# Feed-forward bias summed on GpSimd in place of TensorE, two norms scaled on ScalarE, steps in a new order

## The chip, the cores and the metric

The kernel runs on all 8 cores of one Trainium2 chip. Each core works alone on its share, and there is no exchange between them. The time is device microseconds of the slowest core, as a median of several runs.

## What is computed

Two layers on x of 2 x 1024 x 256 (batch, tokens, width) with a context of 2 x 64 x 256. What matters of the reference:

```python
x = x + _L0_xattn_ref(_layernorm(x, axis=-1), ctx_1024, ...)   # windowed cross attention, 8 heads
x = x + _L0_ffn_ref(_layernorm(x, axis=-1), L0_ffn_W1, L0_ffn_b1, L0_ffn_W2, L0_ffn_b2)
x = x + _L1_xattn_ref(_layernorm(x, axis=-1), ctx_1024, ctx_1024, ...)   # sigmoid attention, 16 heads
x = x + _L1_ffn_ref(_layernorm(x, axis=-1), ...)   # soft mixture of slots: softmax over 1024 slots, gelu, softmax
# in _L0_ffn_ref, for each of 8 groups of 256 tokens, with weights of its own:
h1 = jnp.einsum('gmh,goh->gmo', xg, W1) + b1[:, None, :]
h2 = jnp.einsum('gmo,gho->gmh', h1, W2) + b2[:, None, :]
```

There is no nonlinearity between the two products of the first feed-forward, so the kernel multiplies the weights first: h2 = x (W1 W2) + (b1 W2 + b2). The vector b1 W2 + b2 is the bias that the change is about.

## The kernel before, in words

A core has one batch row of 1024 tokens, as 8 tiles of 128, in four groups of 256 tokens, and runs the first three sublayers for all four groups; from the last sublayer's query side it returns only its own group of 256. The tokens of a group are normed four times: A before the first attention, B before the feed-forward, C before the second attention, D before the slots. A norm is stats and aggr on VectorE (L614, L622), rstd on GpSimd (L395 adds epsilon, L397 raises to the power -0.5; for D only L397), normed on VectorE (L640: subtract the mean, multiply), xT on TensorE (L869: four transposes into bank 0 or 1 by turns), xT_out on ScalarE and VectorE (a rounded part hi, L448, and the rest lo, L604). Most products are made of three matmuls of such parts (L286 to L288).

The work is written as one list of steps, ORDER. A step is a name with indices, and a name may stand for work on several engines. Every engine runs through the list and takes the steps that it knows, in the list's order: each engine's queue is strictly in order and nothing is chosen while the kernel runs. Semaphores tie the engines together. The loads are such steps too (ld_ names, on SyncE's queue).

The first feed-forward: ld_w.g.k loads part k of 4 (512 KB, W1 and W2 rows together) of group g's weights into one of three buffers w12r (L324; from group 3 on it waits for the reader of the buffer). fuse.g.k multiplies W1 W2 of this part into bank 5 (L1007, in single fp32 passes). csplit.g rounds the sum into c_hi and c_lo. xT.Z.g is the bias block on TensorE (function bias): eight products of b1z, which holds b1 in one column of 32 and zeros else, with W2, at four column positions of the array (L883), and one for b2 (L885, with z0, whose first row is b2). Each column group sums over the 128 rows, and the result is rounded to z_hi and z_lo (xT_out.Z.g). ffn.g multiplies the normed tokens by c and adds ones x z_lo and ones x z_hi (L1024, L1025), which sums z over the 128 partitions for every token; it waits for both c_lo and z_lo. Its residual gives x_ready of C.

Of the other steps, l1_keys (L946) multiplies the context by the second attention's key weights and needs ld_kv1; attend.g adds the first attention; se_scale on GpSimd (L402 to L410) scales the slot embeddings and needs squares (ScalarE, L507) of them; heads_v_lo (L419) and wqo_lo (L423) on GpSimd are lo parts of weights; normed_out.D.g there (L415) is xn_lo; own_sum (L432 to L436) sums weights near the end.

## Time and profile before

| | us |
|---|---|
| median of 3 runs | 221.96 (221.67 to 222.34) |
| the profiled execution, whole | 220.08 |
| its span on the slowest core (core 7) | 218.3 |
| spans of the eight cores | 216.4 to 218.3 |
| TensorE busy (matmuls) | 208.8 |
| VectorE, ScalarE, GpSimd busy | 126.8, 99.0, 42.4 |

The profile shows one execution. TensorE's busy time is that of pipelined matmuls, so neighbouring matmuls overlap in it, and how long a step takes is better read from one start to the next. Lines like L1007 are those of the kernel printed above. The clock granted to TensorE was full in all stretches. The weights and all inputs, 16 MB, are loaded mostly in the first 50 us.

### The profile page before, as it was taken

The page shows a single profiled execution, that of the slowest core. Times are in us where ns is not written, and L with a number is a line of the kernel's source. Part 1 is how long each engine was busy: PE and PEld are TensorE (multiplying, and loading weights), DVE is VectorE, ACT ScalarE, POOL GpSimd, SP SyncE. Part 2 cuts the span into 40 slices and gives each one's busy share as a digit, 9 for nine tenths or more (in the row PEclk, how much of TensorE's full clock was granted, in tenths as well). Part 3 has the DMA queues.
Part 4 walks back from the last instruction along what each step waited for, and adds up shares of the span by engine and source line. Part 5 has one row for each costly group of instructions (what it writes and reads, how often), then busy time and mean ns, then how long its engine had stood idle before and what let it go on. Part 6 is the DMA issues. An engine that isn't in the chain of part 4 may idle for free.

```text
span 218.3 us, 4111 instructions; the slowest of 8 cores (216.4 to 218.3 us)
## 1 busy us (share of the span) xinstructions
PE 208.8 (96%) x1664; PEld 189.8 (87%) x1664; DVE 126.8 (58%) x270; ACT 99.0 (45%) x173; POOL 42.4 (19%) x55
## 2 busy tenths in 40 slices
...
DMA packets 4772, 16.74 MB, mean 77 GB/s; under 512 B 529, under 2 KB 913, under 8 KB 4370
## 3 DMA queue, kind: packets, MB, share of 16 engines
q1 hardware_dynamic: 4754, 16.49, 24.0%
q8 instruction: 13, 0.21, 0.4%
...
HBM read 16.23 MB, written 0.26 MB: 76 GB/s over the span
## 4 chain that ended last, share of the span: by engine, by line
PE 79%; DMA 7%; DVE 4%; ACT 3%; SPq 3%; issue 1%; POOL 0%; DVEq 0%
PE psum L286 18%; PE psum L288 17%; PE psum L287 17%; PE psum L1007 11%; DMA w12r<-in_fw 7%; PE psum L869 3%; PE psum L1054 3%; PE psum L1120 2%; PE psum L883 2%; PE psum L1070 1%; ACT ef L540 1%; DVE o_lo L604 1%; PE psum L965 1%; SPq L327 1%; PE psum L885 1%
## 5 line engine op out<-in xcount | busy, mean ns | idle before, releaser
L1007 PE MATMUL psum<-w12r 128*128 128x256 f32 x128 | 30.7, 384 | 1.1 <-DMA w12r<-in_fw 1.1
L1007 PEld LDWEIGHTS psum<-w12r 128*128 128x128 f32 x128 | 23.2, 190 | 4.5 <-DMA w12r<-in_fw 1.3
L286 PE MATMUL psum<-slT_lo,w_hi 128*128 128x256 f32 x64 | 18.3, 287 | 0.0
L286 PE MATMUL psum<-e_lo,xn_hi 128*128 128x256 f32 x64 | 18.3, 287 | 0.0
L286 PE MATMUL psum<-w_lo,h_hi 128*128 128x256 f32 x64 | 18.3, 286 | 0.0
L288 PE MATMUL psum<-w_hi,h_hi 128*128 128x256 f32 x64 | 18.1, 283 | 0.0
L287 PE MATMUL psum<-w_hi,h_lo 128*128 128x256 f32 x64 | 18.1, 283 | 0.0
L287 PE MATMUL psum<-e_hi,xn_lo 128*128 128x256 f32 x64 | 18.1, 283 | 0.0
L288 PE MATMUL psum<-e_hi,xn_hi 128*128 128x256 f32 x64 | 18.1, 283 | 0.0
L288 PE MATMUL psum<-slT_hi,w_hi 128*128 128x256 f32 x64 | 18.1, 283 | 0.0
L287 PE MATMUL psum<-slT_hi,w_lo 128*128 128x256 f32 x64 | 18.1, 283 | 0.0
L614 DVE BATCH_NORM_STATS2 small<-xs 128x6 f32<-128x256 f32 x32 | 11.8, 415 | 10.0 <-DMA xs<-in_x 9.9
L570 ACT ACTIVATE hf<-psum 128x512 f32<-128x512 f32 x16 | 9.6, 597 | 17.4 <-PE psum L288 17.3
L800 DVE CAST h_hi<-hf 128x512 fp32r<-128x512 f32 x16 | 7.2, 448 | 15.0 <-ACT hf L570 14.2
L286 PE MATMUL psum<-xTD_lo,se_hi 128*128 128x256 f32 (+1 forms) x44 | 15.3, 349 | 0.1
L397 POOL TENSOR_TENSOR small<-small 128x2 f32<-128x2 f32 x16 | 11.4, 715 | 20.7 <-DVE small L631 19.7
L287 PE MATMUL psum<-xTD_hi,se_lo 128*128 128x256 f32 (+1 forms) x44 | 14.6, 332 | 0.0
L288 PE MATMUL psum<-xTD_hi,se_hi 128*128 128x256 f32 (+1 forms) x44 | 14.6, 332 | 0.0
L395 POOL TENSOR_SCALAR small<-small 128x2 f32<-128x2 f32 x12 | 2.7, 226 | 53.6 <-DVE small L622 53.6
L540 ACT ACTIVATE ef<-psum,small 128x1024 f32<-128x1024 f32 x8 | 8.9, 1117 | 8.9 <-DVE small L777 8.9
L427 POOL TENSOR_TENSOR w_lo<-w_f,w_hi 128x512 fp32r<-128x512 f32 x4 | 5.2, 1292 | 39.4 <-ACT w_hi L448 39.3
L286 PEld LDWEIGHTS psum<-e_lo,xn_hi 128*128 128x128 f32 x64 | 12.3, 192 | 0.1
...
## 6 DMA issues: line engine op xcount, KB each, us to landing
...
```

The lines of the kernel that those rows point to most:

```text
L286: nc.tensor.matmul(outp, lhs[0], rhs[1], start=start, stop=False, skip_group_check=True)
L287: nc.tensor.matmul(outp, lhs[1], rhs[0], start=False, stop=False, skip_group_check=True)
L288: return nc.tensor.matmul(outp, lhs[0], rhs[0], start=False, stop=stop, skip_group_check=True)
L397: g_.tensor_tensor(sc["rs" + ch], sc["ve" + ch], sc["mhalf"][:, 0:2], ALU.pow).then_inc(rs_ready[ch], 1)
L427: g_.tensor_tensor(quarters(w2_lo, i), quarters(w2_f, i), f(quarters(w2_hi, i)), ALU.subtract).then_inc(w2_lod, 1)
L540: a_.activation(ef[m % 3][:, :], pair(("L", m)), ACT.Exp, bias=sc["ncol"][:, m:m + 1], accum_out=sc["zcol"][:, m:m + 1]).then_inc(l_exp, 1)
L570: a_.activation(hf[j % 2][:, :], bank[4 + j % 2], ACT.Gelu).then_inc(g_act, 1)
L614: v_.bn_stats(sc["bn" + ch][:, 6 * u:6 * u + 6], xs[:, (2 * g + u) * D:(2 * g + u + 1) * D]).then_inc(bn_done[ch], 1)
L800: v_.tensor_copy(h_hi[j][:, :], hf[j % 2][:, :]).then_inc(g_hi, 1)
L869: last = nc.tensor.transpose(xT_bank(ch, g)[:, k * GT + u * P:k * GT + (u + 1) * P], lnx[ch][:, u * D + k * P:u * D + (k + 1) * P], ident)
L1007: last = mm(bank[5][:, m * D:(m + 1) * D], w12r[g % WBUFS][:, w1c + m * P:w1c + (m + 1) * P], w12r[g % WBUFS][:, w2c:w2c + D], start=c == ...
L1054: last = mm(bank[6 + i][:, ct * GT:(ct + 1) * GT], keys[rows, ct * P:(ct + 1) * P], q[g % 2][rows, ct * GT:(ct + 1) * GT], start=n == 0, s ...
```

## The change

The bias block leaves TensorE. In its place GpSimd multiplies W2 of each part by b1, row by row (bias.g.k, prod has 8 x 256 columns), adds the eight pieces and z0 in four steps (bias_sum.g.0 the first of them, bias_sum.g.1 the other three), and leaves z of 128 x 256, which is not yet summed over the partitions; ffn's product with ones does that as before. zsplit.g rounds it: z_hi on ScalarE, z_lo on GpSimd. The buffers of w12r are free for group 3 when fuse and the product of group 0 have read them. For norms A and B, VectorE makes only -mean x rstd (offset, two numbers per row) and ScalarE scales the tokens with it (Identity with scale and bias); C and D stay on VectorE. rstd signals twice in these two, so one wait counts 2 g + 2. The squares of se_scale are written elsewhere. The list of steps is ordered anew.

```diff
                 if g >= WBUFS:
                     sp.wait_ge(w_used, 4 * (g - WBUFS) + k + 1)
-                    sp.wait_ge(xT_psum, XT_TURN["Z", g - WBUFS] + 1)
+                    sp.wait_ge(z_prod, 4 * (g - WBUFS) + k + 1)
                 sp.dma_start(w12r[g % WBUFS][:, part], fw[g, k]).then_inc(in_w[g % WBUFS][k], 16)
 
...
             g_.memset(z0[:, :], 0.0).then_inc(consts, 1)
             g_.memset(sc["mhalf"], -0.5).then_inc(consts, 1)
-            g_.memset(b1z[:, :], 0.0).then_inc(consts, 1)
-            pool.wait_ge(consts, 5)
+            pool.wait_ge(consts, 4)
+
+            def bias(g, k):
+
+                w2k = w12r[g % WBUFS][:, (4 * k + 2) * D:(4 * k + 4) * D]
+                pool.wait_ge(in_pack, 16)
+                pool.wait_ge(in_w[g % WBUFS][k], 16 * (g // WBUFS + 1))
+                if k == 0 and g >= 1:
+                    pool.wait_ge(z_step, 4 * g)
+                pair_of = lambda t: t.rearrange("p (c n) -> p c n", c=2)
+                g_.tensor_tensor(pair_of(prod[:, 2 * k * D:2 * (k + 1) * D]), pair_of(w2k), packs["b1"][:, g * OC + 2 * k:g * OC + 2 * k + 2].unsqueeze(2).to_broadcast([P, 2, D]),
+                                 ALU.mult).then_inc(z_prod, 1)
+
+            def bias_sum(g, i):
+
+                if i == 0:
+                    pool.wait_ge(z_prod, 4 * g + 4)
+                    g_.tensor_tensor(prod[:, 0:4 * D], prod[:, 0:4 * D], prod[:, 4 * D:8 * D], ALU.add).then_inc(z_step, 1)
+                    return
+                pool.wait_ge(z_step, 4 * g + 1)
+                g_.tensor_tensor(prod[:, 0:2 * D], prod[:, 0:2 * D], prod[:, 2 * D:4 * D], ALU.add).then_inc(z_step, 1)
+                pool.wait_ge(z_step, 4 * g + 2)
+                g_.tensor_tensor(prod[:, 0:D], prod[:, 0:D], prod[:, D:2 * D], ALU.add).then_inc(z_step, 1)
+                pool.wait_ge(z_step, 4 * g + 3)
+                pool.wait_ge(in_b2, 16)
+                if g >= 2:
+                    pool.wait_ge(z_lod, g - 1)
+                g_.tensor_tensor(z[g % 2][:, :], prod[:, 0:D], z0[:, g * D:(g + 1) * D], ALU.add).then_inc(z_step, 1)
 
...
+            def zsplit(g):
+                pool.wait_ge(z_hid, g + 1)
+                g_.tensor_tensor(z_lo[g % 2][:, :], z[g % 2][:, :], f(z_hi[g % 2][:, :]), ALU.subtract).then_inc(z_lod, 1)
 
...
-                if ch == "Z":
-                    if g >= 2:
-                        act.wait_ge(b_out, g - 1)
-                    copy(z_hi[g % 2][:, :], xT_bank(ch, g)[:, 0:D], xT_hid)
-                    return
...
+            def zsplit(g):
+                if g >= 2:
+                    act.wait_ge(b_out, g - 1)
+                act.wait_ge(z_step, 4 * g + 4)
+                copy(z_hi[g % 2][:, :], z[g % 2][:, :], z_hid)
...
 
             def normed(ch, g):
+                if ch not in ACT_NORMED:
+                    return
+                act.wait_ge(rs_ready[ch], 2 * g + 2)
+                if g >= 1:
+                    act.wait_ge(xT_psum, XT_TURN[ch, g - 1] + 1)
+                for u in range(2):
+                    a_.activation(lnx[ch][:, u * D:(u + 1) * D], xs[:, (2 * g + u) * D:(2 * g + u + 1) * D], ACT.Identity,
+                                  bias=sc["nb" + ch][:, u:u + 1], scale=sc["rs" + ch][:, u:u + 1]).then_inc(ln_ready[ch], 1)
+
...
+            def offset(ch, g):
+
+                dve.wait_ge(rs_ready[ch], 2 * g + 1)
+                v_.scalar_tensor_tensor(out=sc["nb" + ch], in0=sc["mv" + ch][:, 0:3:2], scalar=-1.0, in1=sc["rs" + ch],
+                                        op0=ALU.mult, op1=ALU.mult).then_inc(rs_ready[ch], 1)
+
             def normed(ch, g):
+                if ch in ACT_NORMED:
+                    offset(ch, g)
+                    return
                 dve.wait_ge(rs_ready[ch], g + 1)
...
-            def bias(g, n):
-
-                pe_.wait_ge(xT_lod, n - 1)
-                if g == 0:
-                    pe_.wait_ge(b1z_ready, 1)
-                    pe_.wait_ge(in_b2, 16)
-                for k in range(WPARTS):
-                    pe_.wait_ge(in_w[g % WBUFS][k], 16 * (g // WBUFS + 1))
-                for c in range(OC):
-                    rows, w2c = slice(PC * (c % 4), PC * (c % 4 + 1)), (4 * (c // 2) + 2 + c % 2) * D
-                    mm(xT_bank("Z", g)[rows, 0:D], b1z[:, (g * OC + c) * PC:(g * OC + c + 1) * PC], w12r[g % WBUFS][:, w2c:w2c + D],
-                       start=c < 4, stop=4 < c, skip_group_check=True)
-                mm(xT_bank("Z", g)[0:PC, 0:D], ident[:, 0:PC], z0[:, g * D:(g + 1) * D], start=False, stop=True, skip_group_check=True).then_inc(xT_psum, 1)
...
                 pe_.wait_ge(c_lod, g + 1)
-                pe_.wait_ge(xT_lod, XT_TURN["Z", g] + 1)
+                pe_.wait_ge(z_lod, g + 1)
                 pe_.wait_ge(xT_lod, XT_TURN["B", g] + 1)
```

The diff of the list itself is long; what follows from it is each engine's queue. SyncE's queue of loads, before and after:

```text
before: ld_pack ld_k0 ld_v0 ld_w.0.0 ld_q0 ld_x.0 ld_w.0.1 ld_o0 ld_bo ld_x.1 ld_x.2 ld_w.0.2 ld_b2 ld_w.0.3 ld_w.1.1
ld_kv1 ld_w.1.0 ld_slot ld_x.3 ld_w.1.2 ld_w.3.1 ld_w.1.3 ld_w.2.0 ld_w.2.3 ld_qo ld_w.2.1 ld_w.3.0 ld_w.2.2
ld_w.3.2 ld_w.3.3
after:  ld_pack ld_k0 ld_x.0 ld_w.0.0 ld_q0 ld_x.1 ld_o0 ld_b2 ld_bo ld_v0 ld_w.0.1 ld_w.0.2 ld_w.0.3 ld_x.2 ld_x.3
ld_w.1.0 ld_w.1.1 ld_kv1 ld_w.1.2 ld_slot ld_w.1.3 ld_w.2.0 ld_w.2.1 ld_w.3.0 ld_w.2.2 ld_w.3.1 ld_qo ld_w.3.3
ld_w.2.3 ld_w.3.2
```

TensorE's queue up to ffn.2, before and after:

```text
before: keys values fuse.0.0 warm.5 heads_k fuse.0.1 xT.A.0 heads_v scores.0 fuse.0.2 xT.A.1 xT.Z.0 fuse.0.3 scores.1
probsT.0 xT.A.2 l1_keys fuse.1.0 attend.0 scores.2 l1_values fuse.1.1 probsT.1 fuse.1.2 attend.1 xT.A.3 xT.Z.1
xT.B.0 fuse.1.3 ffn.0 se.0 probsT.2 scores.3 fuse.2.0 attend.2 fuse.2.1 se.1 xT.B.1 fuse.2.2 ffn.1 fuse.2.3
xT.C.0 probsT.3 xT.Z.2 se.2 fuse.3.0 attend.3 query.0 xT.B.2 xT.C.1 fuse.3.1 se.3 ffn.2
after:  keys fuse.0.0 warm.4 xT.A.0 heads_k warm.5 values scores.0 heads_v fuse.0.1 fuse.0.2 probsT.0 l1_keys xT.A.1
fuse.0.3 attend.0 scores.1 xT.A.2 fuse.1.0 scores.2 l1_values fuse.1.1 fuse.1.2 probsT.1 fuse.1.3 xT.B.0
xT.A.3 attend.1 ffn.0 scores.3 se.0 fuse.2.0 fuse.2.1 probsT.2 fuse.2.2 attend.2 xT.B.1 fuse.2.3 se.1 ffn.1
se.2 probsT.3 fuse.3.0 xT.C.0 attend.3 se.3 fuse.3.1 query.0 xT.B.2 fuse.3.2 sig.0.0 ffn.2
```

GpSimd's queue up to the last of group 3's bias, before and after:

```text
before: rstd.A.0 rstd.A.1 heads_v_lo rstd.A.2 rstd.A.3 rstd.B.0 se_scale rstd.B.1 rstd.C.0 wqo_lo rstd.B.2 rstd.C.1
rstd.C.2 rstd.B.3 rstd.D.0 rstd.C.3
after:  rstd.A.0 bias.0.0 rstd.A.1 bias.0.1 bias.0.2 bias.0.3 bias_sum.0.0 heads_v_lo rstd.A.2 bias_sum.0.1 bias.1.0
bias.1.1 zsplit.0 rstd.A.3 bias.1.2 bias.1.3 bias_sum.1.0 rstd.B.0 se_scale bias_sum.1.1 rstd.B.1 bias.2.0
bias.2.1 bias.2.2 bias.2.3 bias_sum.2.0 zsplit.1 wqo_lo rstd.C.0 rstd.B.2 bias_sum.2.1 bias.3.0 bias.3.1
bias.3.2 bias.3.3 zsplit.2 rstd.C.1 rstd.B.3 bias_sum.3.0 rstd.C.2 bias_sum.3.1 zsplit.3 rstd.C.3
```

ScalarE's queue after, from normed.A.2 to csplit.2:

```text
normed.A.2 xT_out.A.1 csplit.0 zsplit.0 l1_keys_out xT_out.A.2 squares.0 softmax.1 squares.1 normed.A.3
normed.B.0 probsT_out.1 xT_out.B.0 xT_out.A.3 wqo csplit.1 softmax.2 zsplit.1 se_out.0 normed.B.1 probsT_out.2
softmax.3 xT_out.B.1 csplit.2
```

VectorE's queue after, from normed.A.2 to xT_out.C.0 (normed.A and normed.B are only the offset there):

```text
normed.A.2 aggr.A.3 xT_out.A.1 csplit.0 l1_keys_out scores_max.1 xT_out.A.2 scores_out.1 attend_out.0
stats.B.0 softmax_sum.1 scores_max.2 softmax_rec.1 aggr.B.0 se_scale softmax_out.1 l1_values_out normed.A.3
normed.B.0 probsT_out.1 scores_out.2 xT_out.B.0 attend_out.1 xT_out.A.3 stats.B.1 aggr.B.1 softmax_sum.2
csplit.1 softmax_rec.2 softmax_out.2 se_out.0 normed.B.1 scores_max.3 ffn_out.0 probsT_out.2 scores_out.3
stats.C.0 aggr.C.0 attend_out.2 stats.B.2 xT_out.B.1 softmax_sum.3 csplit.2 softmax_rec.3 se_out.1
softmax_out.3 aggr.B.2 normed.C.0 se_out.2 probsT_out.3 ffn_out.1 xT_out.C.0
```

Behind ffn.3 the queues differ only by a few neighbouring steps.

## Rows read from the trace of the kernel before

**Rows 1.** The page: the first line.
```profile
span 218.3 us, 4111 instructions; the slowest of 8 cores (216.4 to 218.3 us)
```
**Rows 2.** Stretches: time, busy us (instructions) of each engine, clock, DMA share, GB/s.
```profile
0.00:23.20 23.20, 20.84 (x176) 18.81 (x176) 7.43 (x23) 3.86 (x9) 4.56 (x13) 1.00 0.89 236
23.20:35.00 11.80, 11.77 (x87) 10.16 (x87) 8.98 (x26) 5.61 (x16) 3.26 (x3) 1.00 0.99 341
35.00:88.00 53.00, 52.91 (x409) 45.42 (x408) 36.25 (x99) 22.48 (x48) 15.93 (x23) 1.00 0.26 89
88.00:112.00 24.00, 20.51 (x202) 16.68 (x200) 16.23 (x45) 11.32 (x21) 7.40 (x9) 1.00 0.26 88
```
**Rows 3.** Waits of TensorE: us in total, times, longest.
```profile
PE psum L1007 <- DMA w12r<-in_fw: 1.1, 1, 1.1
```
**Rows 4.** The chain that ended last: start us, us, what.
```profile
7.23 15.96 DMA w12r<-in_fw
...
36.50 1.73 PE psum L1007 x8
...
41.33 1.00 PE psum L883 x16
42.33 0.41 PE psum L885 x2
```
**Rows 5.** Timeline of TensorE: start us, us, line: scores.1, xT.A.2, l1_keys, ffn.1.
```profile
28.64 0.41 PE L286 MATMUL psum<-a_lo,xT_hiA 128*128 128x128 f32 x1
...
30.36 0.60 PE L869 MATMUL psum<-pack,lnA 128*128 128x128 f32 x4
30.80 1.00 PE L946 MATMUL psum<-pack,wkv1s 128*128 128x64 f32 x8
...
55.86 0.36 PE L286 MATMUL psum<-c_lo,xT_hiB 128*128 128x256 f32 x1
```
**Rows 6.** Instructions of tile wkv1s: its load.
```profile
L352 SPq DMA_DIRECT2D wkv1s<-in_wkv1T x1: 617/617/617, 9.2 to 9.2; - x1
...
DMA to landing us min/median/max: 19.1/19.1/19.1
```
**Rows 7.** Instructions of tile w12r, 8.2 to 8.6 us: the load w.0.3.
```profile
L324 SPq DMA_DIRECT2D w12r<-in_fw x1: 344/344/344, 8.3 to 8.3; - x1
...
DMA to landing us min/median/max: 16.5/16.5/16.5
```
**Rows 8.** Groups by line and form: busy us, mean ns, idle before.
```profile
L397 POOL TENSOR_TENSOR small<-small 128x2 f32<-128x2 f32 x16 | 11.4, 715 | 20.7 <-DVE small L631 19.7
L415 POOL TENSOR_TENSOR xn_lo<-lnD,xn_hi 128x512 fp32r<-128x512 f32 x4 | 5.1, 1287 | 2.2 <-ACT xn_hi L448 2.2
L395 POOL TENSOR_SCALAR small<-small 128x2 f32<-128x2 f32 x12 | 2.7, 226 | 53.6 <-DVE small L622 53.6
L410 POOL TENSOR_TENSOR slot_s<-slot_s,small 128x1024 f32<-128x1024 f32 x2 | 3.8, 1896 | 0.1
L507 ACT ACTIVATE sq<-slot_s 128x256 f32<-128x256 f32 x8 | 3.2, 401 | 0.0
L570 ACT ACT_TABLE_LOAD x2 | 2.6, 1283 | 0.0
L419 POOL TENSOR_TENSOR vw_lo<-vw_f,vw_hi 128x1024 fp32r<-128x1024 f32 x1 | 2.4, 2362 | 1.2 <-ACT vw_hi L448 1.2
L404 POOL TENSOR_TENSOR small<-small 128x8 f32<-128x8 f32 x1 | 1.7, 1657 | 0.1
```
**Rows 9.** Timelines of GpSimd, then of VectorE, near 182 us: start us, us, line.
```profile
181.86 2.40 POOL L432 TENSOR_TENSOR part_sum<-own_l 128x1024 f32<-128x1024 f32 x1 [26.31 <-ACT own_l L580]
184.35 1.36 POOL L434 TENSOR_TENSOR part_sum<-part_sum 128x512 f32<-128x512 f32 x1
...
177.74 0.69 DVE L604 TENSOR_TENSOR h_lo<-hf,h_hi 128x512 fp32r<-128x512 f32 x1
...
184.58 1.66 DVE L604 TENSOR_TENSOR h_lo<-hf,h_hi 128x512 fp32r<-128x512 f32 x1
```

More of the change, by code:

```diff
@@ L41 @@
 CHUNKS = SLOTS // CS
+ACT_NORMED = "AB"
 LN_EPS, NORM_EPS = 1e-5, 1e-12
@@ L50 @@
 ORDER = """
-bias keys_out ld_pack warm.0 warm.1 warm.2 warm.3 warm.4 keys stats.A.0 aggr.A.0 rstd.A.0 values_out rstd.A.1 ld_k0 values
-fuse.0.0 normed.A.0 heads_k_out warm.5 xT_out.A.0 stats.A.1 aggr.A.1 heads_k heads_v_lo heads_v_out fuse.0.1 xT.A.0 heads_v
-rstd.A.2 scores_max.0 ld_v0 normed.A.1 stats.A.2 scores.0 fuse.0.2 xT.A.1 scores_out.0 xT.Z.0 fuse.0.3 scores.1 probsT.0
-xT.A.2 rstd.A.3 aggr.A.2 xT_out.A.1 softmax_sum.0 softmax_rec.0 softmax.0 softmax_out.0 normed.A.2 csplit.0 scores_max.1
@@ new lines @@
+keys stats.A.0 aggr.A.0 fuse.0.0 warm.4 normed.A.0 bias.0.3 xT_out.A.0 xT.A.0 stats.A.1 heads_k warm.5 bias_sum.0.0 values
+heads_v_lo aggr.A.1 ld_o0 heads_k_out scores.0 values_out normed.A.1 rstd.A.2 scores_max.0 ld_b2 scores_out.0 heads_v
+heads_v_out fuse.0.1 fuse.0.2 stats.A.2 bias_sum.0.1 aggr.A.2 softmax_sum.0 probsT.0 softmax.0 l1_keys softmax_rec.0
+softmax_out.0 xT.A.1 stats.A.3 probsT_out.0 bias.1.0 normed.A.2 fuse.0.3 aggr.A.3 attend.0 xT_out.A.1 csplit.0 bias.1.1
+zsplit.0 rstd.A.3 l1_keys_out scores.1 scores_max.1 bias.1.2 ld_bo ld_v0 xT_out.A.2 squares.0 scores_out.1 bias.1.3 xT.A.2
```

98 lines of the change are left out of this document (46 added, 52 removed).

## The prediction

> **What bounds the kernel now.** I read four views, in this order. First the span, 218.3 us on the slowest core [rows 1]; the same execution took 220.1 us as a whole, and the median of the runs shown is 221.96 us. I work on the span and add the difference to the median. Second the stretches [rows 2]: from 23.2 to 88 us TensorE is busy 64.7 of 64.8 us, so every microsecond that it is spared there is a microsecond of the kernel, unless a wait takes its place. Before 23.2 us it is busy 20.8 us, much of it warm-up matmuls, while the DMA engines are 89% busy: this start is set by loads. From 88 to 112 us it idles 3.5 us, waiting for short chains of the other engines. Third TensorE's waits [rows 3]: for a load only once, 1.1 us, for part 2 of the first group's feed-forward weights. Fourth the chain that ended last [rows 4]: the load of that part lands at 7.23 + 15.96 = 23.2 us, and from there the chain is nearly all matmuls, L1007 and the bias matmuls L883 and L885 among them. So three things decide: the landing of the loads, TensorE's work behind them, and who is late when that work shrinks.
>
> **Part 1, what TensorE is spared.** One bias block is 16 matmuls of L883, 1.00 us, and two of L885, 0.41 us [rows 4]: 1.41 us, four times, 5.6 us. All four lie behind 23.2 us in the stretch where TensorE is full. That is the whole possible gain. The memset and copy of b1z and the Z banks' evictions go too; nobody waited for them, so they count nothing.
>
> **Part 2, the new order of the loads.** All loads are in one queue and land in its order. At 23.2 to 35 us they move at 341 GB/s [rows 2], 0.5 MiB in 1.54 us. The load of the layer-1 keys and values (ld_kv1) is issued at 9.2 us and lands 19.1 us later, at 28.3 us [rows 6]; TensorE takes it up at 30.80 us, without a wait [rows 5]. In the new order w.1.0 (0.5 MiB) and x.3 (0.25 MiB) stand ahead of it and nothing ahead of it before has gone behind: 0.75 MiB more, 786 KB / 341 GB/s = 2.3 us, so it lands at 30.6 us. But TensorE's l1_keys step was moved forward, ahead of xT.A.1, fuse.0.3, scores.1 and xT.A.2. TensorE takes its steps strictly in order, so at l1_keys it stands until 30.6 us with fuse.0.3, attend.0 and scores.1 queued behind it, though their weights (w.0.3, before at 8.3 + 16.5 = 24.8 us [rows 7], now 0.25 MiB earlier, 24.0 us) are there. What is done ahead of it takes until about 26.5 to 28.3 us: ld_v0 has been put behind w.0.0, q0, o0, bo and two x loads and lands at about 18 to 19 us, and values, scores.0, heads_v, fuse.0.1, fuse.0.2 and probsT.0 are some 9 us of matmuls. So 2 to 4 us of idle time are there. From l1_keys to ffn.1 TensorE took 55.86 - 30.80 = 25.1 us [rows 5]. Without bias block 1 (1.41) and with what now lies behind l1_keys, two transposes xT (30.80 - 30.36 = 0.44 each), fuse.0.3 and fuse.2.3 (1.73 each, [rows 4]) and scores.1 (about 1.4: 28.64 to 30.36, less the two short matmuls of probsT.0 in it [rows 5]), it is 25.1 - 1.41 + 0.88 + 3.46 + 1.4 = 29.4 us: ffn.1 could start at 60.0 us. Behind it, 218.3 - 55.86 = 162.4 us less fuse.2.3 and two bias blocks, 162.4 - 1.7 - 2.8 = 157.9 us. The end by loads and TensorE alone is 60.0 + 157.9 = 217.9 us, 0.4 us faster than now. The moved l1_keys gives back almost all of the 5.6 us.
>
> **Part 3, GpSimd.** It gets 16 products (128x512), and for each group sums of 1024, 512, 256 and 256 columns and a z_lo subtraction of 256. Nothing in the trace is the product in its size. The nearest row is L410, a multiplication by the same kind of broadcast operand, 1.90 us for 1024 columns; a subtraction without broadcast takes 1.29 us for 512 and 2.36 for 1024 [rows 8]. By the same ratio a product is 1.04 us, with bounds of 0.95 (half of L410) and 1.29 us (L415); I take 1.04, since L410 is the nearest. The sums are 2.4 and 1.3 us, and 256 columns by the same slope 0.75 us. The whole is 16 x 1.04 + 4 x (2.4 + 1.3 + 3 x 0.75) = 40 us on an engine that has been nearly idle, and it runs in order. GpSimd can start its product 0.3 at 24.0 us, when w.0.3 lands. From there to the z_lo of group 1 its queue holds: nine products 9.4, three first sums 7.2, two remainders 3.0 each with their gaps 6.0, heads_v_lo 2.36, four rstd of 0.22 + 0.72 and gaps 4.0, se_scale 6.2 (two of 1.90, the root 1.66 and small ones), two z_lo 1.6 [rows 8]: 36.8 us, so 60.8 us. Most inputs are there long before; GpSimd is full all the way.
>
> To this comes the lock. While GpSimd summed at 181.9 to 184.3 and 184.35 to 185.7 us, a VectorE subtraction with both inputs in SBUF took 1.66 us instead of 0.69 [rows 9]: it ended some 0.5 us after GpSimd's second sum, as if it had waited for it, and the same holds the other way. VectorE has until then three softmax_out (0.43 us), kc_lo (0.43) and six or seven tiny two-input steps, about 2.7 us that GpSimd may stand still; I take half, 1.3 us, and keep 0 and 2.7 as ends. The Trainium skill (SBUF — State Buffer, Who interferes with whom) says that a VectorE instruction with two SBUF inputs and a GpSimd instruction that reads SBUF exclude each other for a whole instruction. By that rule the full 2.7 us would be added; the rows agree that it excludes, and show it once.
>
> So z_lo of group 1 is there at 62.1 us, 2.1 us behind TensorE. ffn.1 now waits for it, and fuse.3.0, attend.3 and query.0 are queued behind that wait. Group 2: from there wqo_lo, two rstd, the remainder, four products and z_lo, 2.4 + 2.0 + 3.0 + 4.2 + 0.8 = 12.4 us and 0.7 of lock, at 75.2 us; TensorE needs some 12.9 us for the same stretch, so hardly a wait. Group 0 has over 10 us to spare, and group 3 some 3 us.
>
> **Part 4, the norms on ScalarE.** Sixteen activations of 128x256 at about 0.40 us (L507 [rows 8]), 6.4 us, on an engine busy 22.5 of 53 us [rows 2]; VectorE is spared the same and gets eight tiny products. The path of a norm grows by one hop: the offset on VectorE and its handover, 0.2 to 0.3 us. ScalarE's zsplit.1 waits for GpSimd, with se_out.0, normed.B.1 and probsT_out.2 queued behind it, about level with attend.2. Between wqo_lo, rstd.C.0, normed.C.0, se_out.2 and probsT_out.3 I find attend.3 some 0.5 us late. Bounds 0 and 1.5; I take 0.5. The steps behind ffn.3 are moved, but the waits that I can follow come to as much as now.
>
> **Sum.** 62.1 + 157.9 + 0.5 = 220.5 us, 2.2 us over 218.3; on the median 221.96 + 2.2 = 224.2 us.
>
> **The rivals.**
> A, the forecast: GpSimd is late at ffn.1, 224.2 us. With 0.95 us products and no lock it is 60.8 - 0.8 = 60.0, no wait at all; with 1.29 us products, 2.7 us of lock and the 256-column sums at 1 us it is over 67 us.
> B: GpSimd is in time and only the wait for ld_kv1 remains. 217.9 us or, with the 0.5, 218.4: 221.6 to 222.1 us. For it speaks that GpSimd's margin is 2 us in a sum of 37. No measurable change.
> C, faster: TensorE's saving survives. Its place is the wait at l1_keys and it decides at the point where ld_kv1 lands before about 28.5 us and z_lo of group 1 before 58.5. For it: part of the loads' time ahead of 23.2 us is lost at 236 GB/s [rows 2], and another mix of rows may go faster. Then 2 us are won: 219.8 us. Against it: 0.75 MiB more must come first.
> D: GpSimd is dear (upper bounds). z_lo of group 1 at about 65.5 us, then group 2 late as well, by 1 us: 65.5 + 1 + 157.9 + 0.5 = 224.9, 6.6 us more: 228.5 us.
> E: ScalarE's Identity needs a table of its own, beside Exp and Copy. Every switch would then be a load; 16 switches of 1.28 us [rows 8] on paths of norms that are nearly on time would cost 5 to 10 us. Squares and copies share a table with Exp now, so I hold it unlikely.
>
> **How the numbers follow.** A 0.48, B 0.19, C 0.15, D 0.13, E 0.05. Two runs of this kernel differ by some 0.3%, 0.7 us. A, D and E are slower but for the low edge of A (0.06 within); B is the same but for 0.06 faster; C is faster: slower 0.60, same 0.19, faster 0.21. The range goes from C's middle to short of D's: 219.8 to 228.0 us.
>
> **What would show it.** TensorE's waits of the new kernel would have l1_keys waiting for wkv1s with 2 to 4 us, ending near 30.6 us, and ffn.1 waiting for a GpSimd subtraction of z with 1 to 4 us at 60 us. GpSimd would be busy over 80 us, nearly without a gap from 24 to 80 us. If the first wait is missing, part 2 is wrong; if GpSimd idles ahead of its zsplit.1, part 3 is. If table loads number over eight, it is E. If TensorE idles elsewhere, above all behind 88 us, my claim that the later waits stay is wrong.

## The result, and the profile after

The changed kernel takes 224.75 us (median of 4 runs, 223.83 to 226.45), the kernel before 221.81 us beside it (4 runs): the ratio is 1.017, with a 95% interval of 1.012 to 1.022. It is slower, by 2.9 us or 1.7%: the interval lies clear of 1 and reaches across 2%. The profiled execution took 224.52 us as a whole. Now and then an execution of any of these kernels falls into a slower state, with a lower clock on one die or both; the ratios and intervals here and below leave those out, and the medians in us do not.

The page of the kernel after, for its slowest core: first line, busy time, granted clock in 40 slices of 5.6 us, and the share of the chain by line.

```profile
span 222.7 us, 4015 instructions; the slowest of 8 cores (217.2 to 222.7 us)
...
PE 208.1 (93%) x1592; PEld 190.0 (85%) x1592; DVE 128.1 (57%) x257; ACT 107.1 (48%) x189; POOL 81.7 (37%) x90
...
PEclk9995599999999999999999999999999999999999
...
PE psum L291 19%; PE psum L293 17%; PE psum L292 17%; PE psum L1037 9%; DMA wv0s<-in_wv 6%; PE psum L1084 2%; PE psum L913 2%; PE psum L1150 2%; PE psum L925 2%; PE psum L966 2%; ACT ef L586 1%; PE psum L1100 1%; PE psum L995 1%; DVE probs L770 1%; ACT ef L590 1%
```

72 matmuls are gone from TensorE and its busy time has hardly fallen (208.8 us before). The clock row says why: in the fourth and fifth slice it stands at 5, half of full speed, where the kernel before has 9 in every slice. On core 4, whose clock stayed full, the busy time did fall, from 208.4 to 204.6 us. GpSimd has doubled, to 81.7 us. And a new name is in the chain, the load of wv0s, with 6%. Next, the spans and mean granted clocks of the cores.

```profile
core 0: 220.5 us, clock 0.985
core 1: 221.7 us, clock 0.983
core 2: 222.7 us, clock 0.976
core 3: 217.3 us, clock 0.991
core 4: 217.2 us, clock 1.000
core 5: 221.7 us, clock 0.984
core 6: 221.6 us, clock 0.985
core 7: 217.5 us, clock 0.990
```

The longer the span, the lower the clock, core by core; the one core with the full clock has the shortest span. (Before, all cores have 1.00 from 16 to 36 us and spans of 216.4 to 218.3.) So the cores must be read apart. TensorE's waits on core 2, the slowest, and then the first of core 0 and of core 4 (engine, line, what it waited for, us in total, times, longest), which answer to [rows 3]:

```profile
PE psum L925 <- DMA wv0s<-in_wv: 2.6, 1, 2.6
PE psum L291 <- DVE o_lo L650: 1.4, 2, 0.9
...
PE psum L1037 <- DMA w12r<-in_fw: 1.1, 1, 1.1
...
PE psum L1016 <- DVE probs L770: 1.0, 1, 1.0
```
```profile
PE psum L976 <- DMA wkv1s<-in_wkv1T: 2.3, 1, 2.3
```
```profile
PE psum L976 <- DMA wkv1s<-in_wkv1T: 2.0, 1, 2.0
```

On cores 0, 3, 4 and 7 TensorE waits 1.7 to 2.3 us at l1_keys (L976) for wkv1s, the wait that was forecast, but it ends at 27.5 to 28.4 us and not at 30.6. On 1, 2, 5 and 6, all four of them long, it waits 2.4 to 3.0 us at values (L925) for wv0s, and at l1_keys not at all, though wkv1s lands later there, at 29.6 to 30.7 us. Core 2's stretches show what follows (time, busy us of TensorE, weight load, VectorE, ScalarE and GpSimd, clock, DMA share, GB/s):

```profile
0.00:16.00 16.00, 13.44 (x108) 12.64 (x108) 4.37 (x13) 4.57 (x10) 4.10 (x13) 1.00 0.85 211
16.00:18.70 2.70, 0.14 (x2) 0.00 (x0) 1.23 (x4) 0.31 (x2) 0.60 (x1) 0.80 0.98 275
18.70:26.00 7.30, 7.25 (x40) 6.65 (x44) 1.86 (x5) 1.09 (x2) 3.30 (x4) 0.50 1.01 341
26.00:28.00 2.00, 2.00 (x24) 0.79 (x16) 0.69 (x1) 0.00 (x0) 2.00 (x1) 0.53 0.96 322
28.00:30.00 2.00, 2.00 (x16) 1.60 (x9) 1.53 (x5) 0.91 (x1) 0.19 (x1) 1.00 1.07 356
...
32.00:64.00 32.00, 30.00 (x189) 26.93 (x189) 22.80 (x55) 17.80 (x46) 30.61 (x33) 1.00 0.50 174
```

TensorE idles for 2.6 us, the granted clock falls from 2.4 to 1.2 GHz before values begins, and it stays there for some 9 us of full work. (On cores 1, 5 and 6 it falls 1 to 2 us after values has begun, and stays down for some 7 us.) The timeline of TensorE over the same time (start us, us, line, operation, in brackets the idle time before and what ended it):

```profile
18.75 3.67 PE L925 MATMUL psum<-hcT,wv0s 128*128 128x64 f32 x16 [2.61 <-DMA wv0s<-in_wv]
...
24.91 3.38 PE L966 MATMUL psum<-wo0s,vB 128*32 128x256 f32 x32
...
32.91 0.44 PE L1016 MATMUL psum<-pack,probs 128*128 128x128 f32 x2 [0.97 <-DVE probs L770]
33.18 1.00 PE L976 MATMUL psum<-pack,wkv1s 128*128 128x64 f32 x8
...
63.95 0.36 PE L291 MATMUL psum<-c_lo,xT_hiB 128*128 128x256 f32 x1 [0.17 <-issue]
```

Values takes 3.67 us, where core 4 takes 1.90, and heads_v (L966) 3.38 instead of 1.93. l1_keys begins at 33.18 us, 2.6 us after its weights landed (issued at 11.91 us, 18.7 us to landing: 30.6 us, to the tenth what was forecast). On core 4 it begins at 27.51 us. Last GpSimd on core 2, from the last product of group 0 (L403) to the z_lo of group 1 (L432):

```profile
24.72 1.04 POOL L403 TENSOR_TENSOR prod<-w12r,pack 128x512 f32<-128x512 f32 x1 [0.21 <-DMA w12r<-in_fw]
25.84 2.36 POOL L410 TENSOR_TENSOR prod<-prod 128x1024 f32<-128x1024 f32 x1
30.22 2.35 POOL L454 TENSOR_TENSOR vw_lo<-vw_f,vw_hi 128x1024 fp32r<-128x1024 f32 x1 [2.03 <-ACT vw_hi L483]
...
63.11 0.73 POOL L432 TENSOR_TENSOR z_lo<-z,z_hi 128x256 fp32r<-128x256 f32 x1
```

z_lo is there at 63.84 us and ffn.1 begins at 63.95. GpSimd and TensorE are level there. GpSimd's one wait on the way, 2.03 us, is for vw_hi, which comes from TensorE's late heads_v.

For the experiments three numbers of a core are enough: the start of l1_keys, the start of ffn.1, and what is left behind it. That rest is 162.4 to 162.6 us on each core of before, and 158.3 to 159.1 in the kernel after, so the time is decided by when ffn.1 begins: at 58.3 us on core 4, 63.95 on core 2, and 55.9 at most before.

### The profile page after: what moved, and what is told of

Its sections match the earlier page's. It is cut to its first block, busy times and chain, and to the rows that moved or that the text cites. A ratio compares the mean times of both kernels' runs of the same rounds, so it can differ in the third digit from the quotient of the medians.

```text
span 222.7 us, 4015 instructions; the slowest of 8 cores (217.2 to 222.7 us)
## 1 busy us (share of the span) xinstructions
PE 208.1 (93%) x1592; PEld 190.0 (85%) x1592; DVE 128.1 (57%) x257; ACT 107.1 (48%) x189; POOL 81.7 (37%) x90
## 4 chain that ended last, share of the span: by engine, by line
PE 76%; DVE 7%; DMA 6%; ACT 5%; SPq 2%; issue 2%; POOL 0%; DVEq 0%
PE psum L291 19%; PE psum L293 17%; PE psum L292 17%; PE psum L1037 9%; DMA wv0s<-in_wv 6%; PE psum L1084 2%; PE psum L913 2%; PE psum L1150 2%; PE psum L925 2%; PE psum L966 2%; ACT ef L586 1%; PE psum L1100 1%; PE psum L995 1%; DVE probs L770 1%; ACT ef L590 1%
## 5 line engine op out<-in xcount | busy, mean ns | idle before, releaser
L1037 PE MATMUL psum<-w12r 128*128 128x256 f32 x128 | 30.0, 381 | 1.1 <-DMA w12r<-in_fw 1.1
L403 POOL TENSOR_TENSOR prod<-w12r,pack 128x512 f32<-128x512 f32 x16 | 16.3, 1043 | 6.4 <-DMA w12r<-in_fw 6.0
L650 DVE TENSOR_TENSOR e_lo<-psum,e_hi 128x1024 fp32r<-128x1024 f32 x8 | 9.6, 1220 | 7.3 <-ACT e_hi L483 7.3
L562 ACT ACTIVATE sig<-psum 128x512 f32<-128x512 f32 x16 | 8.9, 596 | 8.6 <-PE psum L1084 8.6
L483 ACT ACTIVATE pr_hi<-psum 128x512 fp32r<-128x512 f32 x4 | 2.4, 597 | 22.0 <-PE psum L293 22.0
## 6 DMA issues: line engine op xcount, KB each, us to landing
wv0s<-in_wv SPq DMA_DIRECT2D x1, 512.0 KB, 13.1
```

The source lines that it names most:

```text
L403: g_.tensor_tensor(pair_of(prod[:, 2 * k * D:2 * (k + 1) * D]), pair_of(w2k), packs["b1"][:, g * OC + 2 * k:g * OC + 2 * k + 2].unsqueeze( ...
L562: a_.activation(sig[j][:, :], bank[6 + j % 2], ACT.Sigmoid, scale=DH1 ** -0.5).then_inc(s_sig, 1)
L650: v_.tensor_tensor(dst, src, f(hi), ALU.subtract).then_inc(done, 1)
L1037: last = mm(bank[5][:, m * D:(m + 1) * D], w12r[g % WBUFS][:, w1c + m * P:w1c + (m + 1) * P], w12r[g % WBUFS][:, w2c:w2c + D], start=c == ...
```

## The experiments

Each row of a kernel whose list of steps was edited may name a line one lower than the kernel after (L975 for L976); those of experiment 11 name the lines of the kernel before.

**1. v0_early: the load of wv0s first.**

```diff
-... ld_k0 rstd.A.1 ... ld_bo ld_v0 xT_out.A.2
+... ld_k0 ld_v0 rstd.A.1 ... ld_bo xT_out.A.2
```

> The changed kernel with one load moved: ld_v0 directly behind ld_k0. Theory 1 (clock): the changed kernel is slow because TensorE stands 2.6 us at values on the late cores and its clock then is 1.2 GHz from 18 to 27 us, some 4.5 us lost. Here values should not wait and the clock should stay full up to l1_keys; there TensorE still waits for ld_kv1 (same bytes ahead, about 30.6 us) for 3 us or more, and the clock should fall there instead, as it does on core 0 of the changed kernel. Median about 223 us (222 to 224.5). Theory 2 (my prediction as it stood: the kv1 wait and then GpSimd late at ffn.1, clock of no account): values are early, nothing gained behind, ffn.1 at 62 to 63 us by GpSimd; 222.5 to 223.5 us, and the clock stays full.

222.78 us, ratio 1.010 (1.006 to 1.014), against 1.017: some 1.5 us are won back, not all, and the two intervals just overlap. Values begins at 17.4 us on the slowest core, without a wait; the waits go elsewhere:

```profile
PE psum L1036 <- DMA w12r<-in_fw: 1.8, 1, 1.8
PE psum L1015 <- DVE probs L769: 1.7, 1, 1.7
PE psum L975 <- DMA wkv1s<-in_wkv1T: 1.5, 1, 1.5
```

l1_keys begins at 29.8 us, ffn.1 at 61.3, 0.1 us behind z_lo. What stood behind wv0s in the queue (the first weight part) is late in its place. The time fits both theories. The clock fell behind the wait at l1_keys (0.50 from 32 to 34 us on this core), as the first has it, and z_lo is level with ffn.1, which is nearer the second.

**2. l1_late: l1_keys where its weights are surely there.**

```diff
-... softmax.0 l1_keys softmax_rec.0 ... bias.1.3 xT.A.2 fuse.1.0
+... softmax.0 softmax_rec.0 ... bias.1.3 xT.A.2 l1_keys fuse.1.0
```

> The changed kernel with the step l1_keys moved back behind xT.A.2, so that fuse.0.3 and scores.1 no longer stand behind ld_kv1. Theory 1 (clock): on the slowest cores nothing waited for ld_kv1, the wait at values and the half clock stay, so the median is within 0.5% of the changed kernel, 224 to 225 us; only the cores where loads are fast gain 2 us. Theory 2: the wait for ld_kv1 is what costs, so 1.5 to 2.5 us are won, 222.5 us.

227.03 us, ratio 1.025 (1.016 to 1.033): no better, and 2 us over the higher of the two expectations. No core waits for wkv1s any more. The slowest core still waits 3.3 us at values for wv0s, with the clock at 0.50 from 20 to 28 us and again from 40 to 43 us. Two other waits have come. At scores.1, ahead of l1_keys, it is 1.2 us for xT_loA (0.3 in the kernel after): TensorE gets there without the 1 us of l1_keys in front, which seems to be the reason. Behind l1_keys it is 0.5 us for VectorE, since the evictions of l1_keys kept their place in the lists of ScalarE and VectorE and hold up what is behind them. ffn.1 begins at 67.1 us, 1.2 us after z_lo. A step of TensorE can't be moved without its partners; the experiment says only that the early l1_keys is not the larger loss.

**3. both_moved: the two together.**

> Both moves at once: ld_v0 behind ld_k0 and l1_keys behind xT.A.2. Theory 1 says that TensorE stands nowhere for more than about 1 us ahead of 35 us, the clock stays full, and TensorE could start ffn.1 at 57 to 58 us. If GpSimd were in time the median would be about 218 us, faster than before the change. Theory 2 says that z_lo of group 1 is there at 61 to 63 us whatever TensorE does, so that ffn.1 waits 3 to 5 us for GpSimd, and the median is 221 to 223 us.

228.04 us, ratio 1.027 (1.015 to 1.039), where the two theories gave 218 and 221 to 223 us: both miss. Values waits for wv0s on no core. In the profiled execution, at 225.30 us the quickest of the four, the slowest core waited 3.9 us for wk0s, which landed late, with the clock at 0.50 from 12 to 17 us, and 1.1 us for xT_loA as in experiment 2. What makes the others longer still isn't known, so the run decides nothing on wv0s.

**4. fill_values: matmuls in place of the idle time.** Twelve warm-up matmuls whose result nobody reads are added ahead of values; nothing is moved. Work is added, so if idle time is all that is lost, it can't be faster.

```diff
-... bias_sum.0.0 values
+... bias_sum.0.0 warm.6 warm.7 warm.8 values
```

> The changed kernel with 12 more warm-up matmuls ahead of values alone (3 us in place of the wait of 2.6 us), and nothing in l1_keys. Theory 1: no lower clock from 18 to 28 us, l1_keys waits for its load and starts at 30 to 31 us, on some cores with a lower clock behind that wait; median 223 to 224 us, 1 to 2 us faster than the changed kernel. If the clock does not matter: 0 to 0.5 us slower than the changed kernel.

223.89 us (11 runs), before 222.49 beside it: ratio 1.006 (1.003 to 1.010). By ratio it is 1% faster than the kernel after (0.9 us by the medians, each beside another run of before), and the intervals don't meet, with more work and with values no earlier. The stretches of core 0 of this kernel, over the same times as above:

```profile
16.00:18.70 2.70, 2.70 (x26) 2.70 (x25) 1.71 (x7) 0.92 (x4) 0.94 (x2) 1.00 1.01 325
18.70:26.00 7.30, 7.30 (x75) 6.12 (x74) 4.00 (x11) 1.93 (x3) 5.49 (x4) 1.00 0.99 335
```

75 matmuls from 18.7 to 26 us, where core 2 of the kernel after did 40 in the same 7.3 us. And the timeline:

```profile
19.27 1.90 PE L924 MATMUL psum<-hcT,wv0s 128*128 128x64 f32 x16
22.44 1.94 PE L965 MATMUL psum<-wo0s,vB 128*32 128x256 f32 x32
...
28.99 0.44 PE L1015 MATMUL psum<-pack,probs 128*128 128x128 f32 x2 [0.96 <-DVE probs L769]
29.26 1.00 PE L975 MATMUL psum<-pack,wkv1s 128*128 128x64 f32 x8
```

From values to l1_keys it takes 29.26 - 19.27 = 9.99 us, against 33.18 - 18.75 = 14.43 us, with the same 1 us wait for probs in both. So the half clock costs 4.4 us on core 2, more than the 2.6 us wait ahead of it; on cores 1, 5 and 6 the same stretch takes 13.1 to 13.3 us, 3.1 to 3.4 more. Not all of this reaches the end: at full clock TensorE would have had to wait for wkv1s, which landed at 30.65 us on core 2, so of the two together 33.18 - 30.65 = 2.5 us are left at l1_keys. The spans agree. In this kernel the cores with a late wkv1s (30.4 to 31.3 us) take 220.1 to 220.6 us; in the kernel after those with a late one (29.6 to 30.7 us) take 221.6 to 222.7.

**5. fill_both: matmuls in both waits.** The same, and ten more inside l1_keys ahead of its wait for wkv1s.

```diff
-                pe_.wait_ge(in_kv1, 16)
                 pe_.wait_ge(vwf_done, 1)
+                for _ in range(10):
+                    mm(bank[7][:, 0:P], ones[:, :], ones[:, :], start=True, stop=True, skip_group_check=True)
+                pe_.wait_ge(in_kv1, 16)
```

> The changed kernel with idle matmuls in the two waits: 12 more warm-up matmuls ahead of values and 10 inside l1_keys ahead of its wait for the load. Nothing else moves. They only use time in which TensorE stands, and add up to 3 us where it does not. Theory 1 (clock): the clock stays full, values starts at about 19 us, l1_keys at about 30.6 us as the load lands, ffn.1 is reached at about 60 us and waits for GpSimd until 61 to 62 us: median 222 to 223 us, 2 us faster than the changed kernel. If the clock is of no account: not faster than the changed kernel, 224.5 to 226 us.

224.50 us, ratio 1.014 (1.006 to 1.021), the time that was expected if the clock were of no account. Every core has a clock of 0.99 or more and still it is no faster than with one filler. On all eight cores wkv1s had landed before l1_keys began (on core 1 at 29.5 and 32.4 us), so the ten matmuls were at least in part simply added. On the slowest core l1_keys began at 34.2 us, after a 2.0 us wait for the first weight part. A full clock alone, bought with so much filling, brings nothing that can be measured; the interval overlaps with those of experiment 4 and of the kernel after.

**6. swap_bo: bo's load behind wv0s.** In the kernel after the DMA engines move 118 and 138 GB/s from 12 to 16 us on core 2, where they move 294 on core 0.

```diff
-... ld_bo ld_v0 ...
+... ld_v0 ld_bo ...
```

> The changed kernel with one load moved: ld_bo (128 rows read from one row of memory, 128 KB) behind ld_v0 instead of ahead of it. On the late cores the loads ran at only 103 to 170 GB/s from 12 to 16 us, where bo is in the queue, and at 290 to 360 around it; ld_v0 stood behind that. Theory 1 (the wait at values and the clock that falls with it are what costs over the forecast): ld_v0 lands 1.5 to 2.5 us earlier on those cores, values waits under 1 us, the clock is full to l1_keys, which starts at about 30.6 us or earlier; span 218.5 to 220.5, median 221.5 to 222.5 us, 2 to 3 us faster than the changed kernel. Theory 2 (GpSimd's z_lo is what ffn.1 waits for): GpSimd's queue is not moved by this, so under 1 us is won.

224.79 us (10 runs), before 222.49: ratio 1.010 (1.006 to 1.014). The expected 221.5 to 222.5 us were missed. The dip moved with the load: core 2 now has 135 and 121 GB/s from 14 to 18 us. Core 0 has none, and in fill_values, with bo in its old place, core 2 had none either (328 and 342 GB/s). So bo's load, one row of memory read for 128 partitions, can hold the queue back for some 2 us, and doesn't in each execution. It also shows why the move gives so little: the dip now comes behind wv0s, but still ahead of wkv1s. Where bo lands over 1.4 us behind the load ahead of it (cores 1, 2, 4 and 7), wkv1s lands at 30.0 to 31.0 us and the spans are 220.1 to 221.4 us; on the other four it lands at 27.7 to 28.0 and they are 217.3 to 217.9. In the kernel after cores 1, 2, 5 and 6 are those with the dip. The gain is about that of experiment 1 by ratio and nothing by the medians (224.75 us); its interval overlaps with that of the kernel after as well. Two rows of its core 6 show that a wait can also leave the clock alone: 2.4 us at l1_keys, and a mean clock of 1.00 from 16 to 36 us.

```profile
28.04 1.10 PE L975 MATMUL psum<-pack,wkv1s 128*128 128x64 f32 x8 [2.40 <-DMA wkv1s<-in_wkv1T]
```
```profile
16.00:36.00 20.00, 17.48 (x136) 14.68 (x135) 13.84 (x35) 8.55 (x23) 17.06 (x18) 1.00 0.98 331
```

**7. bias_alone: the bias on GpSimd in the old order.** The norms stay on VectorE and the loads where they were; the steps of TensorE's bias are taken out, GpSimd's put in beside them.

```diff
-ACT_NORMED = "AB"
+ACT_NORMED = ""
-... the list of steps of the kernel after
+... the list of before, without bias and xT.Z.g, with bias.g.k behind fuse.g.k,
+    bias_sum.g.0 and bias_sum.g.1 behind bias.g.3, zsplit.g behind csplit.g,
+    rstd.B.1 behind bias_sum.1.1, rstd.B.3 behind rstd.C.2, rstd.C.1 behind bias.3.0
```

> One part of the change alone: the bias summed on GpSimd, in the order of the kernel before, with all norms scaled on VectorE; bias.g.k stands right behind fuse.g.k, the sums behind the last of them, zsplit behind csplit, and rstd.B.1, C.1 and B.3 are moved behind what they would otherwise block. The loads and l1_keys are where they were. TensorE is spared 5.6 us of work at full clock and meets no new wait for a load. GpSimd's z_lo of group 1 would be ready at about 52 to 54 us, level with ffn.1; that of group 2 at about 69 us, against 65 us at which TensorE could use it. My theory gives 1 to 3 us faster than before, 219 to 221 us. If GpSimd were the bound as in my prediction's case D: 223 us or more.

237.67 us, ratio 1.072 (1.067 to 1.077), far from the 219 to 221 us expected. The span of the slowest core is 235.5 us, 17 over before. The two largest waits of its TensorE, 9.1 us together, then rows of VectorE and of GpSimd at the time of the first:

```profile
PE psum L290 <- DVE pT_lo L649: 7.0, 2, 6.7
PE psum L912 <- DVE lnA L694: 2.4, 1, 2.4
```
```profile
62.33 0.75 DVE L806 SCALAR_TENSOR_TENSOR se_lo<-psum,small,se_hi 128x512 fp32r<-128x512 f32 x1 [7.66 <-ACT se_hi L548]
...
63.92 0.41 DVE L649 TENSOR_TENSOR pT_lo<-psum,pT_hi 128x256 fp32r<-128x256 f32 x1
```
```profile
60.55 0.72 POOL L419 TENSOR_TENSOR z<-prod,z 128x256 f32<-128x256 f32 x1
```

GpSimd ends z of group 1 at 61.27 us; ScalarE stands at zsplit.1 until then with se_out.0 queued behind it; VectorE stands 7.66 us at se_out.0 with probsT_out.2 queued behind; TensorE stands 6.7 us at attend.2. So GpSimd's sum, expected at 52 to 54 us as z_lo, holds up what is queued behind its partner on ScalarE, at a step ahead of ffn.1. It would have been late for ffn.1 too: without a new wait TensorE would have been there at 55.86 - 1.41 = 54.45 us (an estimate, from core 7 of the kernel before). The waits bring the clock down besides: it is 0.71 from 24 to 28 us, 0.58 from 36 to 40 and 0.58 from 60 to 72. How the 17 us divide between waits and clock was not worked out. In the new order TensorE has no wait of this kind; it pays at the start of the kernel.

**8. norms_on_dve: the kernel after, its norms back on VectorE.**

```diff
-ACT_NORMED = "AB"
+ACT_NORMED = ""
```

> The changed kernel with norms A and B back on VectorE (the offset step and the 16 activations go), in the changed order. The path of a norm has one hop less, and ScalarE 6 us less to do, VectorE as much more. Where norms are not on the path, as I hold: within 0.5% of the changed kernel, 224 to 225.5 us. If the norms on ScalarE cost: 1 us or more faster.

227.16 us, ratio 1.025 (1.019 to 1.031), against 1.017; "within 0.5% of the changed kernel" was expected and did not come, though the intervals just overlap. Behind ffn.1 it takes 159.9 us on seven cores, against 158.8 to 159.1 in the kernel after where z_lo is as late: the norms on ScalarE save 1.0 us there, in the order made for them. In the old order they weren't tried.

**9. fill_thin: a lighter GpSimd.** The kernel of experiment 4, and each group's first sum over 256 of its 1024 columns; the other three quarters are left out.

```diff
-g_.tensor_tensor(prod[:, 0:4 * D], prod[:, 0:4 * D], prod[:, 4 * D:8 * D], ALU.add)
+g_.tensor_tensor(prod[:, 0:D], prod[:, 0:D], prod[:, 4 * D:5 * D], ALU.add)
```

> The kernel after with twelve idle matmuls ahead of values (as fill_values), and in each group the first sum of GpSimd over 256 columns instead of 1024: three quarters of that sum are left out, 1.6 us of GpSimd a group. It asks whether GpSimd is what ffn.1 stands behind once TensorE keeps its clock (z_lo of group 1 then ended 0.1 us ahead of ffn.1 in most cores). If GpSimd is the bound there: z_lo of group 1 ends 2 to 3 us before ffn.1 begins, and ffn.1 begins up to 1 to 2 us earlier after l1_keys, so about 222.5 us. If the two engines were only level by chance: z_lo earlier, ffn.1 where it was, the time within 0.3 us of fill_values.

223.73 us, ratio 1.011 (1.006 to 1.016); fill_values had 223.89 us and 1.006 in other company. No gain that can be measured. Core 0's GpSimd in fill_values, then in fill_thin:

```profile
59.17 0.72 POOL L431 TENSOR_TENSOR z_lo<-z,z_hi 128x256 fp32r<-128x256 f32 x1
```
```profile
56.20 0.74 POOL L431 TENSOR_TENSOR z_lo<-z,z_hi 128x256 fp32r<-128x256 f32 x1
```

z_lo is 2.95 us earlier, and ffn.1 begins at 59.74 instead of 60.00, 30.3 us after l1_keys instead of 30.7; behind it are 158.3 us instead of 158.7. GpSimd's sums, level with TensorE, cost 0.4 us at ffn.1 and 0.4 behind it. That is not all that GpSimd costs. Ahead of l1_keys, at probsT.0, TensorE waits for VectorE's softmax_out.0, which is held beside GpSimd's vw_lo: 1.0 to 1.9 us on six cores of fill_values, and 1.0 to 1.1 us still on all eight of fill_thin. The longest, on core 1 of fill_values:

```profile
30.29 0.44 PE L1015 MATMUL psum<-pack,probs 128*128 128x128 f32 x2 [1.92 <-DVE probs L769]
```

The z sums are the next bound, not the present one; on the slowest core of this run it was again the load of wkv1s (1.5 us) and a clock of 0.984.

**10. fill_swap: the two remedies together**, with eight matmuls in place of twelve (values comes earlier).

```diff
-... ld_bo ld_v0 ... bias_sum.0.0 values
+... ld_v0 ld_bo ... bias_sum.0.0 warm.6 warm.7 values
```

> The kernel after with the load of bo put behind the load of wv0s, and eight idle matmuls instead of twelve ahead of values. Theory (the load for values is late, and half the clock is its larger price): both remedies together are better than each (ratios 1.010 and 1.006), values starts at 16 to 18.5 us, the clock stays at full speed, about 222.5 to 223.5 us, ratio 1.003. Rival (GpSimd sets ffn.1): no better than fill_values, 1.006.

224.08 us, ratio 1.012 (1.007 to 1.018). Not better than either alone, and not the 1.003 that the theory gave; the rival had 1.006. On four cores the clock is full and the spans are 217.6 to 218.6 us; the other four wait for wkv1s, the slowest for 1.5 us, have 0.98 and take 221.3 to 222.2. A filler guards one wait only, and the kernel has two.

**11. before_v0_late: the late load alone.** The kernel before; nothing of the bias, of the norms or of TensorE's steps is changed.

```diff
-... scores_max.0 ld_v0 normed.A.1 ... ld_bo l1_values_out
+... scores_max.0 normed.A.1 ... ld_bo ld_v0 l1_values_out
```

> The kernel before with nothing changed but the load of wv0s put behind the load of bo. Theory: a late load for values costs by itself, without any bias on GpSimd: values waits 1 to 5 us for it and starts near 19 us instead of 9.3, the clock falls to half for some us behind the wait, l1_keys starts 3 to 5 us later, about 225 to 227 us. Rival (the loss is all GpSimd's): the matmuls of values move into time that was warm-up and waits for w12r anyway, under 0.5 us, 222 to 222.5 us.

233.09 us, ratio 1.053 (1.048 to 1.059): the theory's sign with more than twice its size. The first wait of the slowest core, and its stretches:

```profile
PE psum L894 <- DMA wv0s<-in_wv: 10.3, 1, 10.3
```
```profile
16.00:20.00 4.00, 0.00 (x0) 0.00 (x0) 0.00 (x0) 0.00 (x0) 0.00 (x0) 0.50 1.00 277
20.00:28.00 8.00, 7.68 (x28) 6.96 (x29) 1.58 (x4) 0.00 (x0) 0.00 (x0) 0.50 1.02 341
28.00:35.00 7.00, 7.00 (x84) 5.47 (x84) 2.97 (x8) 1.81 (x5) 0.00 (x0) 1.00 0.67 242
```

In the old order values is nearly the first work, so it waits for the whole delay; again the clock is at half until 28 us, 28 matmuls in 8 us. ffn.1 begins 12.9 us later than before (68.76 against 55.86), and the rest, 162.3 us, is as it was. So the start has no slack: where the loads' order is changed, TensorE's has to be changed with it. The new order does put keys, fuse.0.0, xT.A.0 and heads_k ahead of values, and that covers all but 2.6 us of the delay.

## Why the prediction was right, and where its steps were not

The time was forecast at 224.2 us and came as 224.75; the slowest core's span was forecast at 220.5 and came as 222.7. That the first is so near is in good part luck. The forecast put 221.96 - 218.3 = 3.7 us between span and median, and the kernel after has 2.1. And within the span two errors hide each other, as follows. Of the signs that the prediction named, GpSimd's busy time came (81.7 us, over 80 forecast). The wait of ffn.1 for z did not, and on the slowest core neither did the wait at l1_keys; by its own test part 2 is wrong there.

**Part 1 holds nearly.** From ffn.1 on the kernel needs 158.3 us on cores 3 and 7, where GpSimd is not late, against 162.4: 4.1 us less. Two bias blocks and fuse.2.3 were to give 4.5. About 1 us of the 4.1 seems to come from the norms on ScalarE and not from TensorE's work (experiment 8).

**Part 2: the load was right on the slowest core, the place of the wait was not.** wkv1s landed there at 30.6 us, as forecast, with no wait for it. "At l1_keys it stands until 30.6 us" holds on no core: on the four cores that do wait there, 1.7 to 2.3 us, the load is in at 27.5 to 28.3 us. The step that failed is the one before it: ld_v0 "lands at about 18 to 19 us", it says (it was 18.7), and then counts only what follows as work that is "done ahead" until 28.3 us, at full speed. That TensorE stands still for this load, 2.6 us, was not priced, nor that its clock is halved by it, 4.4 us (experiment 4). Together they put l1_keys at 33.18 us, 2.6 us behind the 30.6 forecast. The Trainium skill (TensorE: Matmul & The Clock Gate, Why this matters for your kernels) advises against idle gaps between bursts of matmuls, because the clock goes back to half after them. Here a 2.6 us wait did it on core 2 and a 2.3 us wait on core 0 (clock 0.51 from 28 to 35 us); of two waits of 2.0 us at l1_keys, core 7's was followed by 0.60 from 28 to 32 us and core 4's by 1.00, and the 2.4 us of core 6 in experiment 6 by 1.00 too.

From l1_keys to ffn.1 it was 30.8 us, 1.4 more than the 29.4 forecast: waits for xT_loA and xT_loB (0.3 and 0.5 us on core 2), and 0.4 for GpSimd by experiment 9.

**Part 3: the time was right, the wait was not.** A product takes 1.043 us (forecast 1.04), the sums 2.36, 1.28 and 0.73. From w.0.3's product to z_lo of group 1 it was 63.84 - 24.72 = 39.1 us, of which 2.03 us is the wait for vw_hi: 37.1 us of queue, against 36.8 and 1.3 of lock. "Most inputs are there long before; GpSimd is full all the way" failed at heads_v_lo on the four cores where values was late. On core 4 it holds: from the same product to z_lo it is 58.22 - 21.16 = 37.1 us. From heads_v_lo on GpSimd is full on core 2 too: from the end of heads_v (28.29 us) to z_lo it is 35.6 us on core 2, and 35.5 in fill_values (24.38 to 59.89). So a late heads_v makes GpSimd as late as TensorE. Of the "2.1 us behind TensorE" some 0.4 us were left at ffn.1 (experiment 9). The steps behind it, group 2 hardly late and group 3 in time, hold.

The lock of [rows 9] was there, and where it was not looked for: on VectorE's side. Its softmax_out.0, ahead of l1_keys, in the chain of the kernel after (start us, us):

```profile
31.23 1.64 DVE probs L770
```

That is 1.64 us where it is 0.41 us at best in this kernel, and it ends 0.3 us behind GpSimd's vw_lo (30.22 to 32.57 us, above). TensorE stood 0.97 us for it. The forecast let GpSimd wait for VectorE and took nothing for the reverse.

**Part 4: a small term, off twice.** The norms' activations are not 0.40 us each, the price of a square:

```profile
L575 ACT ACTIVATE lnA<-xs,small 128x256 f32<-128x256 f32 x8 | 4.4, 592 | 13.2 <-DVE small L682 13.2
...
L543 ACT ACTIVATE sq<-slot_s 128x256 f32<-128x256 f32 x8 | 3.2, 403 | 0.0
```

592 ns against 403. The nearest row had no scale and bias per partition. The Trainium skill (ScalarE: Activation LUTs, What ACT_TABLE_LOAD costs) adds 93 ns for each such operand; by that, 403 + 2 x 93 is an estimate of 589 ns, and the trace agrees. The 0.3 us of wait for xT_loA may be in part its work, as normed.A.2 stands ahead of xT_out.A.1 on ScalarE; that was not tested. And to leave the norms on VectorE isn't free but costs 1.0 us (experiment 8), so the 0.5 us that attend.3 was to be late must be set against a gain that the sum left out.

**Behind ffn.1** 158.75 us came on core 2 where 157.9 + 0.5 were forecast.

So on core 2: l1_keys +2.6, from there to ffn.1 +1.4, less the wait of 2.1 for GpSimd, behind it +0.3: 2.2 us over the span forecast. Two errors, a price left out and a wait that it hid, cancelled in good part. Rival A's time is the measured one and its mechanism isn't quite. Without the values wait and the clock l1_keys would still stand until 30.65 us on core 2, and ffn.1 would begin at about 61.4 us (an estimate, with the 30.8 us from one to the other). The further 3.1 us to the 58.3 of core 4 are the later load. B describes cores 3, 4 and 7 (217.2 to 217.5 us, against 217.9 to 218.4 forecast). C names a point at which the saving survives, wkv1s before 28.5 us and z_lo before 58.5. Cores 3 and 4 reach it (27.5 us both, 58.4 and 58.2 us) and are no faster than before (217.3 and 217.2 us, against 217.2 and 216.4): before, wkv1s was there at 25.4 and 25.5 us. D is out, with products of 1.043 us and not 1.29; E is out, with six table loads now as before.

Experiment 4 shows that the clock, which falls behind TensorE's idle waits, is the larger part of the loss (ratio 1.006 in place of 1.017, with the wait filled and not removed). Experiment 11 shows that the late load costs by itself, and experiment 9 that the z sums of GpSimd cost under 1 us in this order. The rest is argued from traces: the wait beside vw_lo (experiment 9) and the later wkv1s (experiment 6). In the old order GpSimd's sums did cost much (experiment 7). How the 2.9 us divide between wait and clock on each core is worked out from single executions and varies: in the kernel after wv0s lands at 16.0 us on one core and at 18.7 on another.

No version tried beats the kernel before: the lowest ratio, of fill_values, is 1.006 (1.003 to 1.010). The intervals of experiments 1, 5, 6, 9 and 10 overlap with it.
